# A token stream of 768 KB pieces asked for in pairs, with a finer end and spare products in its last group

## The chip, the cores and the metric

The kernel runs on all 8 NeuronCores of one Trainium2 chip. Every core computes 8 of the 64 batch rows and nothing passes between cores. The metric is device time in microseconds of the slowest core. The profiled execution is a single one; the page is that of its slowest core, core 6. Engines: PE is TensorE, DVE VectorE, ACT ScalarE, POOL GpSimd, SP SyncE, which issues all transfers.

## The reference

The reference is a network of four layers behind a token stage. What matters here is the token stage and the first attention:

```python
# x: (64, 5000); weight: (16, 5000, 128); mask: (5000, 128); bias: (16, 128)
h = einsum("bg,egd->bed", x, weight * mask) + bias        # (64, 16, 128), the L0 token stage
h = h + L0_attn(layernorm(h))      # frequency and time attention, six 128x128 projections
h = h + L0_ffn(layernorm(h))       # 8 experts
...                                # layers 1 to 3: attention or state space, then experts
```

Each core needs the whole weight, 16 x 5000 x 128 floats (41 MB), for its 8 rows of x, so the weight is read by every core. Everything after it has 128 rows (8 batch rows by 16 tokens) on 128 columns.

## The kernel before

The 5000 positions are 39 chunks of 128 partitions and a rest of 8, which is handled apart. The 16 tokens are cut into 4 groups of 4. A chunk of a group is 128 partitions x 4 tokens x 128 columns, 256 KB. Three chunks make a piece: 768 KB, 6 KB a partition, contiguous in memory piece by piece. A group has 13 pieces; the last group's last piece is cut into three pieces of one chunk. So there are 54: group 0 is pieces 0 to 12, group 1 13 to 25, group 2 26 to 38, group 3 39 to 53.

The buffer `BIG` has 8 slots of one piece (`TSLOTS`), piece u in slot u % 8. Three engines walk over the same list of pieces, each in a program of its own:

- SP (`tok_sp`, issuing at L229) waits until the piece 8 places back has been used (semaphore `tok_used`) and issues the load. The loads of the mask (three parts, the last one 1728 KB with 13.5 KB a partition) and of the first pack go in between; behind the last piece come `natf`, two packs and six experts.
- VectorE (`tok_dve`, L266) waits for the piece's semaphore and multiplies the piece by the mask in place.
- TensorE (`tok_pe`, through the helper at L182) waits for the mask operation and does 12 products for a piece (4 tokens x 3 chunks, 24 instructions in the profile, because a product of floats is recorded as two), each with 32 stationary columns of x. They add up in one bank for each group.

The attention of group g - 1 is hidden in the stream of group g. `a0_hidden_pe` and `a0_hidden_dve` are called behind the products or the mask of the piece with index i in its group: at i = 0 VectorE takes the statistics of the finished group and the centred rows; i = 1 and 2 have TensorE's transposition and projections; i = 3 VectorE's scaling of the query (L563 to L568) and row copy (L557); i = 4 to 7 the arguments of the exponentials, with ScalarE's exponentials (L539) between them; and for group 2, i = 9 picks the result and lays bias rows. As each engine runs its own program in order, a piece's products stand behind the hidden work of the piece before.

`keep_warm(n, to)` issues n products of the identity with itself into a bank that nobody reads. In `tok_pe` it is called behind each piece from piece 12 on, with n of 3 or 2, but in the last group only for the first 8 pieces (i below 8).

After the last piece of group 3 the attention of that group runs by itself (`a0_dve`, `a0_pe`, `a0_act`), then the norm and the experts of layer 0, and so on to the end of the program.

Of the kernel before, what the change touches and what calls it, by code (L numbers as in the profile page):

```python
# [15 lines left out]
D = 128  # L16
# [4 lines left out]
GC = G // 128  # L21
GREM = G - 128 * GC
CHUNKS = 3
TSLOTS = 8
GROUPS = 4
ET = T // GROUPS
GROWS = ET * BC
# [68 lines left out]
class Signals(dict):  # L96
# [17 lines left out]
    def done(self, name, n=1):  # L114

        return self[name], n + self.base.get(name, 0)
# [32 lines left out]
def build(nc, a, out):  # L149

    ctx = ExitStack()
    with ctx:
        S = Signals(lambda name: ctx.enter_context(nc.semaphore("s_" + name)))
        done = S.done

        def sb(name, shape, dt=F32):
            return ctx.enter_context(nc.sbuf_tensor(name, shape, dt))
# [3 lines left out]
        def bank(b, c0=0, c1=512, rows=128):  # L161
            return PS[0:rows, b * 512 + c0:b * 512 + c1]
# [5 lines left out]
        for k, p in enumerate(packs):  # L168
            at = 0
# [5 lines left out]
        def W(name, c0=0, c1=None):  # L175
            k, rows, at, cols = where[name]
            return WP[k][0:rows, at + c0:at + (cols if c1 is None else c1)]
# [3 lines left out]
        def mm(o, l, r, start=True, stop=True, **kw):  # L181
            return nc.tensor.matmul(o, l, r, start=start, stop=stop, skip_group_check=True, **kw)  # L182
# [13 lines left out]
        ones1 = sb("ones1", [1, P])  # L196
        BIG = sb("big", [128, TSLOTS * CHUNKS * ET * D])
        SIDE = sb("side", [128, GC * 32])
# [3 lines left out]
        def big(at, n, rows=128):  # L202
            return BIG[0:rows, at:at + n]
# [9 lines left out]
        base = sb("base", [128, D])  # L213
        masks = WP[3][:, 0:GC * D]
        pieces = [(g, c, CHUNKS) for g in range(GROUPS) for c in range(0, GC, CHUNKS)]
        pieces[-1:] = [(GROUPS - 1, c, 1) for c in range(GC - CHUNKS, GC)]
        PIECES = len(pieces)
        first_piece = [min(u for u, p in enumerate(pieces) if p[0] == g) for g in range(GROUPS)] + [PIECES]
        mask_parts = [(0, 3), (3, 12), (12, GC)]
        SLOT = CHUNKS * ET * D  # L220

        def tok_bank(g):
            return 4 + g % 2

        def grows(g):
            return slice(g * GROWS, (g + 1) * GROWS)

        def load(sp, dst, src, name):
            sp.dma_start(dst, src).then_inc(S[name], 16)  # L229

        def tok_sp(sp):
            load(sp, xcols[:, :], a["tok_x"], "tokx_loaded")
            for u, (g, c0, n) in enumerate(pieces):
                s = u % TSLOTS
                for k, (m0, m1) in enumerate(mask_parts):
                    if g == 0 and c0 == max(m0 - 2 * CHUNKS, 0):
                        load(sp, masks[:, m0 * D:m1 * D], a["tok_m"][:, m0 * D:m1 * D], f"mask_loaded{k}")
                if u >= TSLOTS:
                    sp.wait_ge(*done("tok_used", u - TSLOTS + 1))
                at = 128 * ET * D * (g * GC + c0)  # L240
                load(sp, big(s * SLOT, n * ET * D), a["tok_w"][at:at + 128 * n * ET * D].rearrange("(p c) -> p c", p=128),
                     f"tok_loaded{s}")
                if u == 6:
                    load(sp, xrem[:, :], a["tok_xrem"], "pack0")
                    load(sp, natb[:, :], a["a0_natb"], "pack0")
                    load(sp, WP[0][:, :], a["pack0"], "pack0")
            load(sp, natf[:, :], a["a0_natf"], "natf")
            load(sp, WP[1][:, :], a["pack1"], "pack1")
            load(sp, WP[2][:, :], a["pack2"], "pack2")
            for x in range(WSLOTS - 1):  # L250
                expert_load(sp, x)
            sp.wait_ge(*done("tok_masked", PIECES))
            sp.wait_ge(*done("tok_used", PIECES))
            expert_load(sp, WSLOTS - 1)

        def tok_dve(dve, o):
            for u, (g, c0, n) in enumerate(pieces):
                s = u % TSLOTS
                if g == 0:
                    for k, (m0, m1) in enumerate(mask_parts):  # L260
                        if c0 == m0:
                            dve.wait_ge(*done(f"mask_loaded{k}", 16))
                dve.wait_ge(*done(f"tok_loaded{s}", 16 * (u // TSLOTS + 1)))
                w = big(s * SLOT, n * ET * D).rearrange("p (c e d) -> p c e d", e=ET, d=D)
                m = masks[:, c0 * D:(c0 + n) * D].rearrange("p (c d) -> p c d", d=D)
                o.tell(V.tensor_tensor(w, w, m.unsqueeze(2).to_broadcast([128, n, ET, D]), ALU.mult), "tok_masked")  # L266
                if u == 10:
                    dve.wait_ge(*done("pack0", 48))
                    o.tell(V.tensor_tensor(W("rem_w"), W("rem_w"), W("rem_m"), ALU.mult), "rem_masked")
                if u == 12:  # L270
                    dve.wait_ge(*done("rem_sum"))
                    o.tell(V.tensor_tensor(base[:, :], bank(6, 0, 128), W("tok_bias"), ALU.add), "base")
                if g:
                    a0_hidden_dve(dve, o, g - 1, u - first_piece[g])
# [8 lines left out]
        def tok_pe(pe, o):  # L283
            pe.wait_ge(*done("tokx_spread"))
            for u, (g, c0, n) in enumerate(pieces):
                s = u % TSLOTS
                pe.wait_ge(*done("tok_masked", u + 1))
                for k in range(n):
                    for el in range(ET):
                        last = mm(PS[32 * el:32 * el + 32, tok_bank(g) * 512:tok_bank(g) * 512 + D], tokx[:, c0 + k, :],  # L290
                                  big(s * SLOT + k * ET * D + el * D, D), c0 + k == 0, c0 + k == GC - 1, tile_position=(0, 32 * el))
                if u == 11:
                    pe.wait_ge(*done("rem_masked"))
                    o.tell(mm(bank(6, 0, 128), xrem[:, :], W("rem_w")), "rem_sum")
                if u - first_piece[g] == 12 - 9 * (g > 0):
                    pe.wait_ge(*done("base"))
                    last = mm(bank(tok_bank(g), 0, D), W("spread")[grows(g), :], base[grows(g), :], False, False,
                              tile_position=(32 * g, 0))
                o.tell(last, "tok_used")
                if g:  # L300
                    a0_hidden_pe(pe, o, g - 1, u - first_piece[g])
                if u == 12:
                    pe.wait_ge(*done("pack0", 48))
                if u >= 12 and u - first_piece[g] < (8 if g == GROUPS - 1 else CHUNKS * GC):
                    keep_warm(3 if u - first_piece[g] < 4 else 2, bank(0 if u - first_piece[g] < 2 else tok_bank(g + 1), 0, 128))


        def rstd_act(o, var, eps, dst, name):
# [31 lines left out]
        def keep_warm(n, to):  # L340

            for _ in range(n):
                mm(to, W("ident"), W("ident"))
# [18 lines left out]
        def ex_of(g, cc):  # L362
            return Ex_last[cc] if g == GROUPS - 1 else Ex[cc % 2]

# [218 lines left out]
        def a0_hidden_dve(dve, o, g, i):  # L583
            if i == 0:
                a0_var_dve(dve, o, g)
                a0_xc_dve(dve, o, g)
            elif i == 3:
                a0_q_dve(dve, o, g)
                a0_row_dve(dve, o, g)
            elif i == 11 and g < GROUPS - 2:  # L590
                a0_ratio_dve(dve, o, g)
# [137 lines left out]
        def expert_load(eng, x):  # L729
            k, s = kind(x), x % WSLOTS  # L730
            if x >= WSLOTS:
                eng.wait_ge(*done("ffn_down", x - WSLOTS + 1))
            load(eng, slot(x, 0, FCOLS[k]), a[f"ffn{k}"][x - FIRST[k]], f"w_loaded{s}")
# [1314 lines left out]
        @block.sync  # L2048
        def _(sp):
            tok_sp(sp)  # L2050

            half3 = packs_columns[3] // 2
            load(sp, WP[3][:, 0:half3], a["pack3"][:, 0:half3], "pack3")
            for x in range(WSLOTS, FIRST[KINDS]):
                expert_load(sp, x)
                if x == FIRST[2] + WSLOTS - 1:
                    load(sp, WP[3][:, half3:], a["pack3"][:, half3:], "pack3b")
                    load(sp, WP[4][:, 0:packs_columns[4]], a["pack4"], "pack4")
            sp.wait_ge(*done("out_ready"))
            load(sp, out, hN[:, :], "stored")  # L2060
            sp.wait_ge(*done("stored", 16))
# [226 lines left out]
```

## Time and profile before

| | us |
|---|---|
| three runs, median | 354.38 |
| the three runs | 354.38, 341.55, 355.67 |
| the profiled execution, its own time | 340.91 |
| its span on the slowest core (core 6) | 339.0 |
| spans of the 8 cores | 334.9 to 339.0 |

Busy on core 6, share of the span: TensorE 292.6 us (86%), VectorE 214.3 (63%), ScalarE 143.2 (42%), GpSimd 29.5 (9%). HBM reads 76.13 MB. The time of an execution is 1.9 us longer than the span of its slowest core. A busy TensorE isn't TensorE at its peak, since its granted clock has two levels, 2.4 GHz (1.00 in the profile) and 1.2 GHz (0.50).

### The profile page before, as it was taken

Reading aid. Unit: us, or ns where it says so; the run is one execution under the profiler, and the core shown is the slowest. Engines: PE = TensorE matmul, PEld = TensorE weight load, DVE = VectorE, ACT = ScalarE, POOL = GpSimd, SP = SyncE. Lnnn points to the kernel's source line nnn. Section 1 sums busy time; section 2 is a strip of 40 time slices with the busy share of each in tenths; the row PEclk is TensorE's granted clock in tenths of the full one; section 3 lists DMA queues with packets and bytes.
Section 4 is the critical chain, followed back from the end, with each engine's and each line's share of the span. In section 5 each row is a group of like instructions: output and inputs, shape, how many; then the busy total and the mean of one; then the engine's idle time right before and its main releaser. Section 6 shows DMA issues by size and latency. Waiting matters only on the chain.

```text
span 339.0 us, 8020 instructions; the slowest of 8 cores (334.9 to 339.0 us)
## 1 busy us (share of the span) xinstructions
PE 292.6 (86%) x3293; PEld 238.1 (70%) x3293; DVE 214.3 (63%) x459; ACT 143.2 (42%) x417; POOL 29.5 (9%) x56
## 2 busy tenths in 40 slices
PE   0326489998999799799999999999999999999997
PEld 0214358666757565565998799658898976889996
DVE  0446787978977896662566776596388868346122
ACT  2000001620440153025674634691568747547663
POOL 2000000000000000000761013072000000000000
PEclk9999999999999999769999999999999999999999
DMA  7999999999999999999473028990006750005870
GB/s 199 316 339 338 336 332 346 326 342 326 334 322 346 330 341 321 325 326 346 136 207 120 3 82 279 317 362 29 2 0 188 247 189 0 4 2 140 290 256 8
DMA packets 16167, 76.72 MB, mean 226 GB/s; under 512 B 1793, under 2 KB 2433, under 8 KB 15490
## 3 DMA queue, kind: packets, MB, share of 16 engines
q1 hardware_dynamic: 16130, 76.20, 68.9%
q8 instruction: 26, 0.43, 0.5%
q14 instruction: 11, 0.09, 0.1%
HBM read 76.13 MB, written 0.07 MB: 225 GB/s over the span
## 4 chain that ended last, share of the span: by engine, by line
PE 57%; DMA 24%; DVE 12%; ACT 3%; issue 2%; SPq 1%; DVEq 0%; ACTq 0%
PE banks L182 56%; DMA big<-tok_w 24%; DVE big L266 4%; DVE big L1464 1%; SPq L229 1%; ACT big L539 1%; PE banks L351 1%; DVE big L1446 0%; DVE stat L314 0%; ACT big L1867 0%; DVE xT L334 0%; ACT big L803 0%; DVE xN L329 0%; DVE y L1468 0%; ACT weights L539 0%
## 5 line engine op out<-in xcount | busy, mean ns | idle before, releaser
L266 DVE TENSOR_TENSOR big<-big,weights 128x1536 f32<-128x1536 f32 (+1 forms) x54 | 91.0, 1698 | 40.8 <-DMA big<-tok_w 39.9
L182 PE MATMUL banks<-weights 128*128 128x128 f32 (+4 forms) x632 | 87.9, 344 | 0.4 <-ACT weights L539 0.4
L182 PE MATMUL banks<-big,side 128*32 128x128 f32 x1248 | 55.2, 321 | 35.9 <-DVE big L266 35.8
L182 PEld LDWEIGHTS banks<-weights 128*128 128x128 f32 (+2 forms) x632 | 64.4, 180 | 23.7 <-issue 22.1
L182 PEld LDWEIGHTS banks<-big,side 128*32 128x32 f32 x1248 | 37.6, 127 | 48.3 <-DVE big L266 31.3
L310 ACT ACTIVATE stat<-stat,eps 128x1 f32<-128x1 f32 x11 | 3.2, 295 | 87.6 <-DVE stat L315 87.6
L182 PE MATMUL banks<-wslot,hid 128*128 128x128 f32 x280 | 36.9, 276 | 0.5 <-DVE zN L835 0.5
L182 PEld LDWEIGHTS banks<-wslot,hid 128*128 128x128 f32 x280 | 33.9, 192 | 0.9 <-ACT big L807 0.6
L182 PE MATMUL banks<-xT,wslot 128*128 128x128 f32 x240 | 31.4, 277 | 0.1
L182 PEld LDWEIGHTS banks<-xT,wslot 128*128 128x128 f32 x240 | 28.9, 192 | 0.5 <-DVE hid L821 0.3
L803 ACT ACTIVATE hid<-banks,weights 128x128 f32<-128x128 f32 x72 | 20.3, 370 | 8.1 <-PE banks L182 8.1
L835 DVE SCALAR_TENSOR_TENSOR hN<-banks,gate,hN 128x128 f32<-128x128 f32 x27 | 9.5, 351 | 22.3 <-PE banks L182 22.0
L539 ACT ACTIVATE weights<-banks 128x1024 f32<-128x1024 f32 x14 | 13.9, 1024 | 17.5 <-PE banks L182 17.5
L182 PE MATMUL banks<-big 64*64 64x64 f32 (+4 forms) x278 | 18.5, 257 | 1.0 <-DVE big L1458 0.4
L182 PEld LDWEIGHTS banks<-big 64*64 64x64 f32 (+2 forms) x278 | 12.8, 138 | 5.6 <-issue 2.6
L928 POOL TENSOR_TENSOR big<-weights,xN 128x1024 f32<-128x1024 f32 x1 | 2.4, 2356 | 158.1 <-DVE xN L329 158.1
L182 PE MATMUL banks<-big,weights 128*128 128x128 f32 (+5 forms) x100 | 13.0, 300 | 0.4 <-ACT big L539 0.2
L803 ACT ACTIVATE big<-banks,weights 128x128 f32<-128x128 f32 x40 | 11.3, 364 | 3.2 <-PE banks L182 3.2
L182 PEld LDWEIGHTS banks<-big,weights 128*128 128x128 f32 (+5 forms) x100 | 10.4, 169 | 3.1 <-issue 1.7
L826 DVE SCALAR_TENSOR_TENSOR hid<-banks,nb,big 128x128 f32<-128x128 f32 x40 | 11.3, 344 | 1.3 <-ACT big L807 1.0
L182 PE MATMUL banks<-weights,big 64*64 64x64 f32 (+6 forms) x104 | 11.2, 267 | 0.8 <-ACT big L1857 0.4
L796 ACT ACTIVATE hid<-banks,weights 128x128 f32<-128x128 f32 x32 | 9.0, 379 | 3.8 <-PE banks L182 3.8
(383 smaller groups left out, 354.3 us busy)
## 6 DMA issues: line engine op xcount, KB each, us to landing
big<-tok_w SPq DMA_DIRECT2D x51, 768.0 KB, 15.8
wslot<-ffn SPq DMA_DIRECT2D x31, 512.0 KB, 5.3
wslot<-ffn SPq DMA_DIRECT2D x8, 384.0 KB, 4.1
side<-ffn SPq DMA_DIRECT2D x5, 512.0 KB, 5.4
weights<-pack SPq DMA_DIRECT2D x1, 2387.5 KB, 17.0
weights<-pack SPq DMA_DIRECT2D x1, 2387.0 KB, 22.0
weights<-pack SPq DMA_DIRECT2D x1, 2052.5 KB, 21.4
weights<-tok_m SPq DMA_DIRECT2D x1, 1728.0 KB, 15.5
```

What stands on the lines that cost most here:

```text
L182: return nc.tensor.matmul(o, l, r, start=start, stop=stop, skip_group_check=True, **kw)
L229: sp.dma_start(dst, src).then_inc(S[name], 16)
L266: o.tell(V.tensor_tensor(w, w, m.unsqueeze(2).to_broadcast([128, n, ET, D]), ALU.mult), "tok_masked")
L310: o.step(A.activation(dst, var, ACT.Ln, bias=eps[:, 0:1]))
L351: o.tell(nc.tensor.transpose(bank(7, 0, 128), xN[:, :], W("ident")), "ln_turned")
L539: o.tell(A.activation(ex_of(g, cc), PS[:, b0 * 512:(b0 + 2) * 512], ACT.Exp), "a0_exp")
L796: last = A.activation(hid_slot(x)[:, f * 128:(f + 1) * 128], up(x, f), ACT.Relu, bias=W("f0_b1", 4 * e + f, 4 * e + f + 1))
L803: last = A.activation(dst[:, f * 128:(f + 1) * 128], up(x, f), func, bias=W(name, 4 * e + f, 4 * e + f + 1), scale=-1.0 if k == 2 else 1.0)
L826: last = V.scalar_tensor_tensor(out=hid_slot(x)[:, at], in0=up(x, f), scalar=nb2[:, 4 * e + f:4 * e + f + 1], in1=exp_slot(x)[:, at], op0= ...
L835: o.tell_step(V.scalar_tensor_tensor(out=sink, in0=result(x), scalar=g[:, e:e + 1], in1=sink, op0=ALU.mult, op1=ALU.add), "ffn_sum")
L928: o.tell(Q.tensor_tensor(xb[:, :, :], W("f0_b2").rearrange("p (e d) -> p e d", d=D), xN[:, :].unsqueeze(1).to_broadcast([128, 8, D]), ALU. ...
L1464: o.tell(V.tensor_tensor_scan(quarter(dA[c], q), quarter(dA[c], q), bank(4 + q), 0.0, ALU.mult, ALU.add), "a2_scan")
```

## The change

`PAIRED = 44`: pieces 0 to 43 are asked for in pairs (0,1), (2,3) to (42,43), with one transfer and one semaphore for a pair: 1536 KB, 12 KB a partition. The two slots of a pair lie side by side, and on the host the two pieces are put side by side for each partition. SP waits until both slots of a pair are free, VectorE waits for the pair's semaphore before each of its two pieces. Pieces from 44 on are asked for one by one.

The last two pieces of the last group, in place of the last one, are cut into single chunks. There are now 56 pieces, group 3 is pieces 39 to 55, and 50 to 55 hold one chunk each. There are 34 transfers in place of 54.

In the last group, `keep_warm` is also called behind pieces with i of 8 and more, but for the last two pieces: two products behind pieces 47, 48 and 49, one behind each of 50 to 53.

```diff
+PAIRED = 44
...
-        pieces[-1:] = [(GROUPS - 1, c, 1) for c in range(GC - CHUNKS, GC)]
+        pieces[-2:] = [(GROUPS - 1, c, 1) for c in range(GC - 2 * CHUNKS, GC)]
...
+        loads = [(u, u + 2) for u in range(0, PAIRED, 2)] + [(u, u + 1) for u in range(PAIRED, PIECES)]
+        load_of = {u: k for k, (u0, u1) in enumerate(loads) for u in range(u0, u1)}
...
-            for u, (g, c0, n) in enumerate(pieces):
-                s = u % TSLOTS
+            for x, (u, end) in enumerate(loads):
+                g, c0, _ = pieces[u]
+                n = sum(chunks for _, _, chunks in pieces[u:end])
...
-                if u >= TSLOTS:
-                    sp.wait_ge(*done("tok_used", u - TSLOTS + 1))
+                if end > TSLOTS:
+                    sp.wait_ge(*done("tok_used", end - TSLOTS))
                 at = 128 * ET * D * (g * GC + c0)
-                load(sp, big(s * SLOT, n * ET * D), a["tok_w"][at:at + 128 * n * ET * D].rearrange("(p c) -> p c", p=128),
-                     f"tok_loaded{s}")
+                load(sp, big(u % TSLOTS * SLOT, n * ET * D), a["tok_w"][at:at + 128 * n * ET * D].rearrange("(p c) -> p c", p=128),
+                     f"tok_loaded{x % TSLOTS}")
...
-                dve.wait_ge(*done(f"tok_loaded{s}", 16 * (u // TSLOTS + 1)))
+                dve.wait_ge(*done(f"tok_loaded{load_of[u] % TSLOTS}", 16 * (load_of[u] // TSLOTS + 1)))
...
                 if u >= 12 and u - first_piece[g] < (8 if g == GROUPS - 1 else CHUNKS * GC):
                     keep_warm(3 if u - first_piece[g] < 4 else 2, bank(0 if u - first_piece[g] < 2 else tok_bank(g + 1), 0, 128))
+                elif u >= 12 and u < PIECES - 2:
+                    keep_warm(2 if n > 1 else 1, bank(0, 0, 128))
```

## Rows read from the trace of the kernel before

**Rows 1.** Spans and mean granted clock of three of the cores.

```profile
core 3: 338.1 us, clock 0.990
core 6: 339.0 us, clock 0.985
core 7: 335.4 us, clock 0.995
```

**Rows 2.** Stretches of core 6: busy time by engine, clock, DMA share, GB/s.

```profile
core 6: us, PE busy (x) PEld busy (x) DVE busy (x) ACT busy (x) POOL busy (x), PEclk, DMA share, GB/s
14.00:18.00 4.00, 1.51 (x24) 0.99 (x24) 0.49 (x1) 0.00 (x0) 0.00 (x0) 1.00 0.95 326
22.00:62.00 40.00, 29.44 (x410) 21.27 (x411) 29.33 (x27) 3.79 (x15) 0.00 (x0) 1.00 1.00 338
102.00:138.00 36.00, 33.14 (x534) 23.41 (x526) 28.61 (x26) 9.40 (x24) 0.00 (x0) 1.00 1.00 336
140.00:144.00 4.00, 3.07 (x49) 2.52 (x50) 2.90 (x5) 0.00 (x0) 0.00 (x0) 0.50 0.98 305
152.00:156.00 4.00, 3.64 (x40) 1.28 (x32) 0.06 (x1) 3.49 (x4) 0.00 (x0) 1.00 1.05 362
```

**Rows 3.** Timeline of core 6, last group: start, us, instructions [idle before].

```profile
118.42 1.76 DVE L266 TENSOR_TENSOR big<-big,weights 128x1536 f32<-128x1536 f32 x1 [0.93 <-DMA big<-tok_w]
...
120.10 0.29 DVE L563 MAX8 small<-banks 128x8 f32<-128x128 f32 x1
...
122.17 5.10 DVE L266 TENSOR_TENSOR big<-big,weights 128x1536 f32<-128x1536 f32 x3
...
123.99 0.86 PE L182 MATMUL banks<-big,side 128*32 128x128 f32 x24 [0.44 <-DVE big L266]
...
134.91 1.57 PE L182 MATMUL banks<-big,side 128*32 128x128 f32 x48
...
138.37 0.86 PE L182 MATMUL banks<-big,side 128*32 128x128 f32 x24
139.12 3.56 DVE L266 TENSOR_TENSOR big<-big,weights 128x1536 f32<-128x1536 f32 x4 [0.81 <-DMA big<-tok_w]
...
140.93 2.79 PE L182 MATMUL banks<-big,side 128*32 128x128 f32 x48 [1.70 <-DVE big L266]
```

**Rows 4.** Timeline of core 3, last group.

```profile
116.80 0.86 PE L182 MATMUL banks<-big,side 128*32 128x128 f32 x24 [0.88 <-DVE big L266]
...
126.30 0.86 PE L182 MATMUL banks<-big,side 128*32 128x128 f32 x24
...
137.22 1.52 PE L182 MATMUL banks<-big,side 128*32 128x128 f32 x48
...
142.75 0.42 PE L182 MATMUL banks<-big,side 128*32 128x128 f32 x8 [0.25 <-DVE big L266]
```

**Rows 5.** Timeline of core 7, its last products of the token stream.

```profile
141.68 0.43 PE L182 MATMUL banks<-big,side 128*32 128x128 f32 x8 [0.18 <-DVE big L266]
```

**Rows 6.** Stretches of core 3, columns as in rows 2.

```profile
118.00:122.00 4.00, 4.00 (x38) 3.21 (x37) 2.25 (x2) 0.54 (x3) 0.00 (x0) 0.60 1.00 347
144.00:148.00 4.00, 3.22 (x15) 2.37 (x14) 2.36 (x9) 2.03 (x10) 0.00 (x0) 0.76 0.95 308
```

**Rows 7.** Timeline of SP on core 6: the mask's third part, piece 43.

```profile
3.07 0.55 SPq L229 DMA_DIRECT2D weights<-tok_m  x1
...
106.57 0.33 SPq L229 DMA_DIRECT2D big<-tok_w  x1
```

**Rows 8.** DMA issues of core 6 in the stretches around these two: KB, us to landing.

```profile
weights<-tok_m SPq DMA_DIRECT2D x1, 1728.0 KB, 15.5
...
big<-tok_w SPq DMA_DIRECT2D x1, 768.0 KB, 14.1
```

**Rows 9.** Timeline of core 6: spare products, two and three in a row.

```profile
111.78 0.71 PE L182 MATMUL banks<-weights 128*128 128x128 f32 x4
...
122.61 0.94 PE L182 MATMUL banks<-weights 128*128 128x128 f32 x6
```

**Rows 10.** The chain that ended last, core 6: the norm's turn before layer 0's experts.

```profile
161.14 0.34 PE banks L351
```

More of the change, by code:

```diff
@@ L2265 @@
     steps = [(g, c, CHUNKS) for g in range(GROUPS) for c in range(0, GC, CHUNKS)]
-    steps[-1:] = [(GROUPS - 1, c, 1) for c in range(GC - CHUNKS, GC)]
-    shared["tok_w"] = np.concatenate([tw[g, :, c:c + n].reshape(-1) for g, c, n in steps])
+    steps[-2:] = [(GROUPS - 1, c, 1) for c in range(GC - 2 * CHUNKS, GC)]
+    blocks = [tw[g, :, c:c + n].reshape(128, -1) for g, c, n in steps]
+    blocks = [np.concatenate(blocks[u:u + 2], axis=1) for u in range(0, PAIRED, 2)] + blocks[PAIRED:]
+    shared["tok_w"] = np.concatenate([x.reshape(-1) for x in blocks])
     shared["tok_m"] = w["L0_tok_mask"][:rem].reshape(128, GC * D)
```

## The prediction

> **What bounds the kernel now.** I read the spans of the cores first. The time is that of the slowest core, and in the profiled execution that is core 6 with 339.0 us, next core 3 with 338.1; core 7, with no half clock behind its stream, takes 335.4 [rows 1]. Then the busy shares by stretch: in the stretches 22 to 62 and 102 to 138 us the DMA share of core 6 is 1.00 and the rate 338 and 336 GB/s, and nearly all of that is the token stream [rows 2]. So the stream's bytes set when the last data is there.
>
> The timeline of the last group (pieces 39 to 53) shows a second chain beside it. In TensorE's program the hidden attention of group 2 lies between the products of the pieces, so it goes from piece to piece in step. On core 6 piece 42 is masked as it lands at 118.42; VectorE then does its part of the attention (from MAX8 at 120.10 until 122.17) and masks piece 43; the products of piece 43 start at 123.99, as that mask ends [rows 3]. From there to the products of pieces 47 and 48 (134.91) it is 10.92 us, on core 3 as well (126.30 to 137.22) [rows 3, 4]. Both cores have the same 10.92 us, though their landings differ, so this stretch is the chain TensorE to ScalarE and back, not the data. Piece 49 follows 3.46 us later on core 6, when the context is picked and the bias rows are laid. In the end both meet: on core 6 piece 50 and the three single chunks are masked from 139.12 to 142.68, and the last product ends at 143.72 [rows 3]. The chain would have been done some 2 us before that. It is nearly late, and this decides the forecast.
>
> After the last product nothing depends on the token stream any more. Core 7 takes 335.4 - 142.1 = 193.3 us from there to its end, core 3 338.1 - 143.2 = 194.9, core 6 339.0 - 143.7 = 195.3 [rows 1, 3 to 5]. The excess of 1.6 and 2.0 us is TensorE's clock: the granted clock is 0.50 on core 6 from 140 to 144 us (1.2 GHz instead of 2.4) and 0.76 on core 3 from 144 to 148 [rows 2, 6]. Before it fell on core 6 TensorE was waiting for masks between the last pieces.
>
> **Pairs, transfer side.** 44 pieces of 768 KB become 22 requests of 1536 KB, 12 KB a partition. Bytes, order and queue stay the same. SP saves 22 issues of 0.33 us [rows 7], all of them hidden: SP issues far ahead of what lands. What a 12 KB row costs the stream isn't in this trace. The nearest row of that length is the 1728 KB mask request (13.5 KB a partition), issued at 3.07 and landed 15.5 us later; in the stretch in which it moves, 14 to 18 us, the rate is 326 GB/s against 336 to 338 for the pieces [rows 2, 7, 8]. Behind the stream, the pack with 9 KB a partition moves at 305 (140 to 144 us) and experts with 4 KB at 362 (152 to 156) [rows 2]. No order by length can be seen. I take 0, as the closest row is within 3% and sits beside the ramp of the start. The bounds: pieces 2 to 43 are 42 x 0.79 MB = 33 MB, 98 us at 337 GB/s. At 318 this is 5.9 us more, at 305 10.3 us more, at 362 6.8 us less.
>
> SP's wait is the second transfer question: a pair is asked for when both of its slots are free, so its first half goes out one piece (2.36 us) later, and the pieces free their slots up to 2.3 us later (below). All later loads queue behind that wait on SP. Piece 43 is in the queue for 14.1 us [rows 8], of which only 2.36 are its own transfer: some 11 us of other data lie ahead of it. Less 4.7, some 6 are left. I cost the wait at nothing; were that cover gone, each pair would cost what is missing.
>
> **Pairs, the waiting side.** This is the cost. The first half of a pair can be masked only once the second half has landed too, then both masks run in a row. In group 3 the pairs are (38,39), (40,41), (42,43). Piece 43 lands on core 6 at 106.57 + 14.1 = 120.7 [rows 7, 8]. So mask 42 runs from 120.7 to 122.5, VectorE's attention part takes the 2.07 us that it takes now (120.10 to 122.17), mask 43 ends at 122.5 + 2.07 + 1.76 = 126.3 against 123.99 now: a slip of 2.3 us. The parts before it (statistics after piece 39, the projections after piece 41) slip by no more, since the landing of 39 and 41 is masked 1.76 us later and TensorE has gaps of 0.9 us there (core 3, before piece 40) [rows 4]. On core 3 the half clock in its earlier part (0.60 from 118 to 122) [rows 6] has the chain behind the data, so the data's delay costs less. Its products of piece 40 start at 116.80 [rows 4] and would wait for the landing of 41 (VectorE masks it at once today, at 116.7) and one more mask, 118.5. I take a slip of 1.7 us for core 3, bounds 0 (the chain is late anyway) and 2.3 (core 6).
>
> The row shows that piece 42 is usable at 118.42, as it has its own semaphore. The Trainium skill (DMA: Bandwidth & Descriptors, "Why a DMA increments its semaphore by 16 and not by 1") says that only the full count of 16 means that the data is there; an intermediate value tells nothing about which bytes have landed. That speaks against merging. If halves could be seen separately, the sum below would be 1.7 us less.
>
> **Spare products.** Behind pieces 47, 48, 49 two each, behind four of the six single chunks one each: 10. One costs 0.94 - 0.71 = 0.23 us at full clock (three take 0.94, two 0.71) [rows 9]. Four of them stand behind 47 and 48, two behind 49, four in the tail. Were data the limit, a gap like the 1.7 us before piece 50 on core 6 [rows 3] would hide them. With the chain late they are all on the path: 10 x 0.23 = 2.3 us. What they give back is the clock: no half clock at 140 on core 6, worth the 2.0 us above, but that is spent on a core which then no longer ends last.
>
> **Single chunks.** Three more splits. VectorE pays 4 x 0.6 for a row of single chunks against 1.76 for three in one, so about nothing; the last mask can end 0.6 us earlier (six masks 0.6 apart from 138.3 reach 142.1, and now it is 142.68) [rows 3]. Hidden behind the chain, so 0. Their slots make the last request wait for piece 47 instead of 45, on core 3 until 138.9 + 0.8 = 139.7. It lands 3 us later, before its products are due. The loads behind it (natf, two packs, six experts) start at about 140 on SP instead of 131. They are 5.5 MB, 16 us at 337 GB/s, so all are there by 159; the turn of the norm ahead of the expert stage stands at 161.1 on core 6 now [rows 10] and will be later. I take 0; were they late, the stage would wait by as much.
>
> **The sum**, core 3: products of piece 43 at 126.3 + 1.7 = 128.0; + 10.9 = 138.9 for piece 47; + 3.3 (3.46 on core 6 with half clock at its end) + 4 x 0.23 = 143.1 for piece 49; + 0.8 + 0.5 = 144.4; six single chunks 2 x 0.86 and four spare ones 0.9 make 147.0, against 143.2 now. With 193.3 us behind it that is 340.3. The clock may still fall behind the stream as on core 3 now (1.6 us, I count 0.6): 340.9. Core 6 would end at 145.3 + 193.3 = 338.6. Outside the span lie 340.91 - 339.0 = 1.9 us, so 342.8 us stands against the 340.91 of the profiled execution: +1.9 us. The profiled execution stands by the lowest of the three runs (341.55); the other two are at 354.38 and 355.67, and no row says at which of these levels the next median falls. A difference carries over: 354.38 + 1.9 = 356.3 us.
>
> **Rivals.** (a) The slip is absorbed: landings and chain meet so that data stays the limit. For it: the chain is done 2 us early on core 6 now. Then the half clock goes and little else: core 3's last product at 143.2, plus 193.3 and 0.6, is 337.1, a gain of 1.9 us: 352.5.
> (b) Larger requests move faster. For it only that 362 GB/s has been reached at all [rows 2]; against it, those were the shortest rows. 6.8 us less, with the 1.9: 349.5. The Trainium skill (DMA: Bandwidth & Descriptors, "Measured") has as a rule to batch to 1 MiB or more for at least 75% of peak. By its table 1 MB goes at 341 GB/s and 16 MB at 425. The trace doesn't bear it out: requests lie in a queue, and the DMA share is 1.00 already.
> (c) Long rows move slower, the case on the other side. The place is the stream from 18 us on, the price 5.9 us at 318 GB/s and 10.3 at 305, on top of the 1.9: 362.2 and 366.6. It is slower by over 2% from 320 GB/s down. For it: 326 with 13.5 KB rows and 305 with 9 KB rows.
> (d) The spare products don't keep the clock and the gaps between pairs, now wider, let it fall in the stream more often; half clock in the chain costs 2 us. Then 358.3.
>
> **How the numbers follow.** My forecast, with (d) as its upper part, 0.64; (a) 0.19; (b) 0.05; (c) 0.12. The range has to take in both levels of the runs. At the lower level these cases give 338 for (a) to 346; at the upper one 352 to 360. With (c) at its mild end I set 338 to 360. A measurement of this kernel tells about 2% from no change. Faster by more than that needs (b) beyond its price: 0.05. Slower by more: 0.12. Within: 0.83.
>
> **What would show it.** In the profile after: products of piece 43 on most cores 2 us later, at 126 to 128; still 10.9 us to piece 47; the last product at 145 to 147 with no wait for the transfer before it; DMA rate 330 to 338 from 22 to 62 us; no 0.50 clock between 140 and 146. It is wrong if masks of the last chunks still come after a wait for the transfer and the products right behind them, or if the rate from 22 to 62 us lies outside 325 to 345.

## The result, and the profile after

The changed kernel is slower: the ratio of its time to that of the kernel before is 1.0194 with a 95% interval of 1.0117 to 1.027. The interval leaves open whether it is slower by more than 2%. Forecast was +1.9 us, or 1.0055, which lies below the interval. The medians are 349.97 us (344.92 to 362.96, seven runs) against 354.38 before (338.12 to 356.26, seven runs), and they point the wrong way.

In some executions of either kernel the cores of one die run some per cent longer at a lower clock; 354.38 is such an execution and 349.97 is not, and the ratios, times and mean core spans in this document leave such executions and dies out. The kernel before then takes 341.55, 338.12 and 340.26 us, the changed one 349.97, 346.15, 346.63 and 344.92. A "mean core span" below is the mean over the cores, beside the same mean for the kernel before on the same chip.

The spans of the cores come first, as they did before [rows 1]. The profiled execution took 349.97 us.

```profile
core 0: 340.6 us, clock 0.955
core 1: 342.6 us, clock 0.965
core 2: 339.8 us, clock 0.960
core 3: 348.1 us, clock 0.926
core 4: 341.0 us, clock 0.995
core 5: 342.8 us, clock 0.965
core 6: 342.2 us, clock 0.950
core 7: 339.3 us, clock 0.965
```

Two things are to be seen. Every core is slower than the slowest was before (core 6 with 339.0), and core 3 stands 5.3 us above the next. These are two losses with different causes. The common one shows on core 7, whose last group had full clock. Its timeline (start, us, instructions, idle before) answers to rows 3 to 5:

```profile
119.60 1.76 DVE L270 TENSOR_TENSOR big<-big,weights 128x1536 f32<-128x1536 f32 x1 [0.72 <-DMA big<-tok_w]
...
121.33 0.30 DVE L569 MAX8 small<-banks 128x8 f32<-128x128 f32 x1
...
125.22 0.86 PE L183 MATMUL banks<-big,side 128*32 128x128 f32 x24
...
136.14 0.86 PE L183 MATMUL banks<-big,side 128*32 128x128 f32 x24
136.94 0.71 PE L183 MATMUL banks<-weights 128*128 128x128 f32 x4
...
139.78 0.69 DVE L270 TENSOR_TENSOR big<-big,weights 128x512 f32<-128x512 f32 x1 [1.32 <-DMA big<-tok_w]
...
142.32 0.43 PE L183 MATMUL banks<-big,side 128*32 128x128 f32 x8
142.67 0.49 PE L183 MATMUL banks<-weights 128*128 128x128 f32 x2
143.09 0.43 PE L183 MATMUL banks<-big,side 128*32 128x128 f32 x8
...
145.41 0.65 PE L183 MATMUL banks<-big,side 128*32 128x128 f32 x16
```

Piece 42 is masked at 119.60, the attention part starts with MAX8 at 121.33, the products of piece 43 start at 125.22, those of piece 47 at 136.14: 10.92 us, as before. Then the spare products (x4 and x2, two records each) alternate with the token products until 146.06. The last mask starts at 139.78, 6.3 us before the end: no product waits for data any more. Before, this core ended at 142.11 [rows 5]. Its chain of waits has a single entry from the first product of piece 43 to the last one:

```profile
125.22 20.88 PE banks L183 x310
```

So all this time the chain is TensorE's own program, with no wait for VectorE, ScalarE or data in it.

Core 3 has the second loss. The stretches of the span (busy time by engine, clock, DMA share, GB/s), then its chain of waits:

```profile
22.00:62.00 40.00, 25.09 (x339) 17.73 (x340) 26.42 (x20) 1.23 (x6) 0.00 (x0) 0.53 1.00 337
62.00:102.00 40.00, 39.04 (x595) 27.08 (x594) 34.31 (x35) 14.62 (x37) 0.00 (x0) 1.00 0.96 314
102.00:138.00 36.00, 32.91 (x434) 23.82 (x433) 28.80 (x27) 8.53 (x22) 0.00 (x0) 0.81 0.94 320
122.00:134.00 12.00, 12.00 (x100) 9.69 (x104) 9.36 (x11) 3.65 (x14) 0.00 (x0) 0.50 0.99 339
```

```profile
106.11 12.04 DMA big<-tok_w
...
118.25 1.77 DVE big L270
...
120.06 34.82 PE banks L183 x420
```

From 122 to 134 us TensorE is busy all the time at a granted clock of 0.50, which is 1.2 GHz. From 120.06 on the chain is TensorE alone for 34.82 us. Its products of piece 43 start at 133.08, piece 47 at 144.92 (11.84 us, 0.92 of them clock), and the last product ends at 154.83.

The whole difference between the two profiled executions adds up when each core's span is cut at the same places. The means of the eight cores:

| part | before | after | difference |
|---|---|---|---|
| start of piece 43's products | 124.83 | 127.85 | +3.0 |
| from there to piece 47's | 10.92 | 11.04 | +0.1 |
| from there to the last product | 6.69 | 9.92 | +3.2 |
| from there to the end | 193.71 | 193.25 | -0.5 |
| span | 336.15 | 342.05 | +5.9 |

Without core 3 the first row is 124.62 and 127.10, +2.5. The third row is the telling one: before, it ranged from 5.49 to 8.81 us, by how late the last data was; after, it is 9.92 on every core. A stretch of the same length on all cores is one that no transfer decides. The last row gives back the half clock behind the stream that cores 3 and 6 had [rows 1, 6].

### The profile page after: what moved, and what is told of

Its sections match the earlier page's. It is cut to its first block, busy times and chain, and to the rows that moved or that the text cites. A ratio compares the mean times of both kernels' runs of the same rounds, so it can differ in the third digit from the quotient of the medians.

```text
span 348.1 us, 8042 instructions; the slowest of 8 cores (339.3 to 348.1 us)
## 1 busy us (share of the span) xinstructions
PE 298.9 (86%) x3313; PEld 242.4 (70%) x3313; DVE 212.8 (61%) x461; ACT 143.0 (41%) x417; POOL 29.4 (8%) x56
## 4 chain that ended last, share of the span: by engine, by line
PE 63%; DMA 18%; DVE 11%; ACT 3%; issue 2%; SPq 1%; DVEq 0%; ACTq 0%
PE banks L183 62%; DMA big<-tok_w 18%; DVE big L270 4%; DVE big L1470 1%; SPq L232 1%; ACT big L545 1%; PE banks L357 0%; DVE stat L320 0%; DVE big L1452 0%; ACT big L1873 0%; ACT stat L316 0%; DVE xT L340 0%; DVE xN L335 0%; ACT big L809 0%; DVE y L1474 0%
## 5 line engine op out<-in xcount | busy, mean ns | idle before, releaser
L270 DVE TENSOR_TENSOR big<-big,weights 128x1536 f32<-128x1536 f32 (+1 forms) x56 | 89.6, 1640 | 46.2 <-DMA big<-tok_w 45.9
L183 PE MATMUL banks<-weights 128*128 128x128 f32 (+5 forms) x652 | 94.1, 348 | 0.4 <-ACT weights L545 0.4
L183 PE MATMUL banks<-big,side 128*32 128x128 f32 x1248 | 56.9, 326 | 37.9 <-DVE big L270 37.7
L183 PEld LDWEIGHTS banks<-weights 128*128 128x128 f32 (+2 forms) x652 | 68.7, 184 | 25.4 <-issue 23.3
```

## The experiments

The first question was which of the three parts costs what. Theory: late first halves of the pairs and spare products in the path. Rivals: the longer rows or SP's wait, and the finer cut.

**e1_pairs.** Pairs alone, with the old end and no spare products.

```diff
-        pieces[-2:] = [(GROUPS - 1, c, 1) for c in range(GC - 2 * CHUNKS, GC)]
+        pieces[-1:] = [(GROUPS - 1, c, 1) for c in range(GC - CHUNKS, GC)]
...
-                elif u >= 12 and u < PIECES - 2:
-                    keep_warm(2 if n > 1 else 1, bank(0, 0, 128))
```

> Pairs alone: the old end (only the last piece in single chunks) and no spare products. Theory (the cost is two parts, the pairs' late first half and the spare products in TensorE's program): products of piece 43 start at 125 to 128 us as in the changed kernel, 10.9 us later piece 47's; the last product 5.8 us behind that, so 142 to 145; the clock is at half level in much of 22 to 60 us as in the changed kernel; ratio to the kernel before 1.005 to 1.010. Rival (the spare products are the whole cost): ratio 1.000, last product at 142. Rival (12 KB rows or SP's wait starve the stream): ratio 1.015 and more, with piece 43 landing later than 121 us.

Measured: ratio 1.0072 (1.0031 to 1.0113); mean core span 336.83 against 335.17. Core 0:

```profile
119.52 1.76 DVE L270 TENSOR_TENSOR big<-big,weights 128x1536 f32<-128x1536 f32 x1 [0.68 <-DMA big<-tok_w]
...
121.28 0.30 DVE L567 MAX8 small<-banks 128x8 f32<-128x128 f32 x1
...
125.17 0.86 PE L183 MATMUL banks<-big,side 128*32 128x128 f32 x24
...
136.10 1.52 PE L183 MATMUL banks<-big,side 128*32 128x128 f32 x48
...
138.13 1.35 PE L183 MATMUL banks<-natb,ones 1*128 1x128 f32 x6
139.42 2.17 PE L183 MATMUL banks<-big,side 128*32 128x128 f32 x72
```

Piece 43 starts at 125.2 to 127.9 on the eight cores, a mean of 126.41 and 1.6 above the kernel before. The chain to piece 47 is 10.9 us again. From piece 47 to the last product it is 136.10 to 141.59 on core 0, 5.49 us, and TensorE waits for nothing in it: the chain has become the limit here, and this is the shortest that stretch can be. It is 5.49 on four of the eight cores and 5.70 to 6.84 on the others, three of which wait 0.6 to 1.0 us for the mask of piece 50. The mean of this stretch is 5.9 us against 6.7 before, so a part of the slip is absorbed. The pairs cost about 0.7%.

**e9_gate.** SP waits as for a pair, but each piece stays a request of its own with its own semaphore; old end, no spare products.

```diff
-                load(sp, big(u % TSLOTS * SLOT, n * ET * D), ..., f"tok_loaded{x % TSLOTS}")
+                for v in range(u, end):
+                    load(sp, big(v % TSLOTS * SLOT, n * ET * D), ..., f"tok_loaded{v % TSLOTS}")
...
-                dve.wait_ge(*done(f"tok_loaded{load_of[u] % TSLOTS}", 16 * (load_of[u] // TSLOTS + 1)))
+                dve.wait_ge(*done(f"tok_loaded{s}", 16 * (u // TSLOTS + 1)))
```

> SP waits for both slots of a pair as in the changed kernel, but asks for the two pieces with two requests of 768 KB, each with its own semaphore; old end, no spare products. It keeps the gate of the pair and takes away the merged landing and the 12 KB rows. Theory (the slip is the first half waiting for the second to land): products of piece 43 back at 123.4 to 126.3, ratio 1.000 to 1.003, less than e1_pairs. Rival (SP's later gate is the cost): the same ratio and the same start of piece 43 as e1_pairs.

Measured: ratio 1.0005 (0.995 to 1.006); mean core span 335.44 against 335.17. Core 6:

```profile
117.51 1.76 DVE L271 TENSOR_TENSOR big<-big,weights 128x1536 f32<-128x1536 f32 x1 [0.88 <-DMA big<-tok_w]
...
119.19 0.29 DVE L568 MAX8 small<-banks 128x8 f32<-128x128 f32 x1
...
121.26 5.13 DVE L271 TENSOR_TENSOR big<-big,weights 128x1536 f32<-128x1536 f32 x3
123.07 0.86 PE L183 MATMUL banks<-big,side 128*32 128x128 f32 x24 [0.18 <-DVE big L271]
```

Mask 42 runs as piece 42 lands, and piece 43 starts at 123.07; on six cores it is 122.8 to 124.7, on two with half clock ahead of it 127.3. The later requests cost nothing that these runs resolve. What costs is the merged request: the mean start of piece 43's products is 126.41 with it and 124.60 without. The intervals of the two ratios overlap a little, so this rests on the starts as much as on the ratios. The two kernels differ in the row length too, 12 KB against 6 KB, but not in the rate: from 22 to 62 us all cores move 333 to 340 GB/s in e1_pairs and 335 to 342 here. The Trainium skill (DMA: Bandwidth & Descriptors, "Why a DMA increments its semaphore by 16 and not by 1") allows only the full count as a sign that data is there. No run here reads a lower count; the two runs show what it costs to have one count for two pieces.

**e7_p38.** Pairs for pieces 0 to 37 only, new cut of the end, no spare products.

```diff
-PAIRED = 44
+PAIRED = 38
...
-                elif u >= 12 and u < PIECES - 2:
-                    keep_warm(2 if n > 1 else 1, bank(0, 0, 128))
```

> Pairs only for pieces 0 to 37, so the last group and the piece before it are asked for one by one; the new end, no spare products. Theory (what costs is the slip of the last group's attention, not the pairs as such): products of piece 43 at 123 to 126, ratio 0.998 to 1.003. Rival (pairs slow the stream or the clock in groups 0 to 2, and that arrives at the end): ratio 1.006 and more, like the pairs alone.

Measured: 341.4 and 339.33 us against 339.2, 339.21 and 340.19 (too few for a ratio); mean core span 335.99 against 335.24. Piece 43 starts at 124.2 to 125.9. Seven of its cores show half clock at some time between 21 and 60 us, where the first pairs are, and their last products end at 140.6 to 143.3 all the same. So pairs ahead of the last group are nearly free. What costs is the last group's three: e3_nospare below is this kernel with them, and its mean core span is 337.97.

**e2_end.** The other half of the change: new cut and ten spare products, no pairs.

```diff
-PAIRED = 44
+PAIRED = 0
```

> No pairs (every piece asked for by itself), the new end with six single chunks and ten spare products. Theory: products of piece 43 at 123.4 to 126.3 as in the kernel before; from piece 47's products to the last product 9.9 us, so the end at 144 to 147; no wait for the transfer before it; ratio 1.008 to 1.015. Rival (the pairs are the whole cost, spare products hide in gaps): last product at 142 to 143, ratio 1.000.

Measured: ratio 1.0096 (1.0059 to 1.0134); mean core span 338.61 against 335.17. Core 0:

```profile
136.44 0.86 PE L183 MATMUL banks<-big,side 128*32 128x128 f32 x24
...
142.62 0.42 PE L183 MATMUL banks<-big,side 128*32 128x128 f32 x8
142.97 0.49 PE L183 MATMUL banks<-weights 128*128 128x128 f32 x2
143.39 0.43 PE L183 MATMUL banks<-big,side 128*32 128x128 f32 x8
...
145.71 0.64 PE L183 MATMUL banks<-big,side 128*32 128x128 f32 x16
```

Piece 43 is back at 123.3 to 125.5, and the stretch behind piece 47 is 9.92 us on every core, as in the changed kernel (136.44 to 146.35 here). So this stretch belongs to the new end. From one single chunk to the next it is 0.77 us (142.62 to 143.39), where nine chunks in a row take 2.17, or 0.24 each: a spare product there costs 0.53. The two ratios together, 0.72% and 0.96%, make 1.7% of the 1.94%, which is the same within their intervals.

**e3_nospare.** The changed kernel without the spare products, to part them from the finer cut.

```diff
-                elif u >= 12 and u < PIECES - 2:
-                    keep_warm(2 if n > 1 else 1, bank(0, 0, 128))
```

> The changed kernel without the ten spare products. Theory: from piece 47's products to the last one 5.8 to 6.5 us in place of 9.9; ratio 1.006 to 1.010, so 1 to 1.3% of the 1.9% go. Rival (the clock needs them): half clock between 138 and 150 us on several cores and a ratio no better than 1.015.

Measured: a single time, 342.41 us, so no ratio; mean core span 337.97 against 335.17, which is 1.1 us above e1_pairs. Core 5:

```profile
143.50 1.95 PE L183 MATMUL banks<-big,side 128*32 128x128 f32 x64
145.49 0.69 DVE L270 TENSOR_TENSOR big<-big,weights 128x512 f32<-128x512 f32 x1 [3.46 <-DMA big<-tok_w]
146.24 0.43 PE L183 MATMUL banks<-big,side 128*32 128x128 f32 x8 [0.78 <-DVE big L270]
```

Here the last chunk does wait for its transfer, on four of the eight cores. Its request went out at 141.1 us, when piece 47's products had freed the slot, and landed 4.4 us later. The stretch behind piece 47 is no longer for that: 5.95 us in the mean against 5.93 in e1_pairs, where some cores wait for piece 50 instead. What e3_nospare has more stands elsewhere. In the two profiles 0.8 us of it is behind the last product: core 1, 2 and 7 show half clock at 147 to 152 us and take 194.8 to 194.9 us to the end instead of 193.25, as this run's rival expected of some cores, and two others take 194.1. The rest is ahead of piece 47, where core 4 alone lost 1.6 us to half clock at 126 us. So in this one profile the finer cut without spare products costs 0.8 us behind the stream, and its late last request is not what costs.

**e8_cut.** The finer cut alone: no pairs, no spare products.

```diff
-PAIRED = 44
+PAIRED = 0
...
-                elif u >= 12 and u < PIECES - 2:
-                    keep_warm(2 if n > 1 else 1, bank(0, 0, 128))
```

> No pairs and no spare products, only the finer cut of the end (six single chunks). Theory (the cut is worth up to 0.6 us of masking and costs nothing): last product at 140.5 to 143, ratio 0.998 to 1.001. Rival (the last request, which waits for piece 47's slot, lands late): the last product waits for the transfer and comes after 143; ratio 1.003 or more.

Measured: 338.1 and 340.62 us against 339.2, 339.21 and 340.19; mean core span 335.55 against 335.24, which so few runs don't separate from nothing. The last product ends at 139.8 to 141.9, earlier than in the profile before (141.6 to 143.7), but of the six cores without half clock behind the stream five need 193.8 to 194.2 us from there. Core 6, layer 0's experts; first SP and TensorE in its timeline, then a piece of its chain of waits:

```profile
162.20 10.91 SPq L232 DMA_DIRECT2D wslot<-ffn  x6
...
170.74 1.13 PE L183 MATMUL banks<-xT,wslot 128*128 128x128 f32 x8 [0.70 <-DMA wslot<-ffn]
```

```profile
162.20 8.40 DMA wslot<-ffn
```

The expert asked for at 162.20 lands 8.40 us later and TensorE waits 0.70 us for it. In the kernel before core 7 asks for the same expert at 162.39, and it lands in 4.7 us:

```profile
wslot<-ffn SPq DMA_DIRECT2D x1, 512.0 KB, 4.7
```

From 162 to 166 us the DMA share is 0.99 here and 0.75 there. The loads behind the stream were asked for some 6 us later than on this core before (136.92 against 130.85 for `natf`), so they are still in the queue. Four of the eight cores wait 0.3 to 0.7 us for this expert, and none did before.

**e10_gap.** The kernel before with two spare products behind piece 49 only, where core 6 had its gap of 1.7 us.

```diff
+                elif u == first_piece[GROUPS - 1] + 10:
+                    keep_warm(2, bank(0, 0, 128))
```

> The kernel before with two spare products behind piece 49 alone, in the gap in which TensorE waits for the mask of piece 50. Theory (spare products are free only where TensorE waits for data, and may save the half clock at 140 us): ratio 0.995 to 1.001, no half clock between 138 and 144. Rival (any spare product in the last group is in the path): ratio 1.002 to 1.004.

Measured: no time that can be compared, so no ratio; mean core span 335.27 against 335.24. From piece 47 to the last product it is 6.27 us on seven cores and 6.74 on core 4, within what the kernel before has (5.49 to 8.81). The same 6.27 on seven cores says that the two products do lie in the chain, at 0.39 us each above 5.49. On no core did the clock fall at 140 us, where three of eight did in the profile before, but one fell at 144.8. That these two products keep the clock is not shown. The spans show no cost, as the chain had that much slack.

The second question was the price of a spare product, 0.23 us in the forecast.

**e5b_six.** No pairs, new cut, and only the six spare products behind pieces 47 to 49.

```diff
-                elif u >= 12 and u < PIECES - 2:
-                    keep_warm(2 if n > 1 else 1, bank(0, 0, 128))
+                elif u >= 12 and n > 1:
+                    keep_warm(2, bank(0, 0, 128))
```

> No pairs, the new end, and only the six spare products behind pieces 47, 48 and 49; the four behind single chunks are left out. Theory (a spare product costs 0.33 us behind a large piece and 0.49 alone behind a single chunk): from piece 47's products to the last product 9.92 - 4 x 0.49 = 8.0 us. Rival (the four hide between the masks): 9.9 us as with ten.

Measured: a single time, 345.07 us, against 342.75, 341.24, 344.17 and 342.18 for the kernel before on the same chip; mean core span 338.79 against 338.30. From piece 47 to the last product 7.69 us on every core. Six spare products thus cost 7.69 - 5.49 = 2.20 us, 0.37 each, and the four behind single chunks 9.92 - 7.69 = 2.23, 0.56 each. Both prices are above the forecast's. The stretch is 0.3 us shorter than this run expected, as the four that were left out cost 0.56 each and not 0.49.

Core 7 of this kernel shows one thing more (columns as in rows 2):

```profile
118.00:130.00 12.00, 12.00 (x103) 9.54 (x104) 8.02 (x10) 3.65 (x14) 0.00 (x0) 0.50 0.99 321
```

It has half clock for over 12 us in the last group, and its piece 43 starts at 131.36, 4.7 us above the mean of the other seven, as core 3 of the changed kernel did. This kernel has no pairs.

**e11_together.** As e2_end, but the four single ones stand together behind piece 53.

```diff
-                elif u >= 12 and u < PIECES - 2:
-                    keep_warm(2 if n > 1 else 1, bank(0, 0, 128))
+                elif u >= 12 and (n > 1 or u == PIECES - 3):
+                    keep_warm(2 if n > 1 else 4, bank(0, 0, 128))
```

> No pairs, the new end, ten spare products as in e2_end, but the four of the single chunks stand together behind piece 53. Theory (a spare product alone pays for changing between column-tiled and full products and back, some 0.25 us, beside its 0.23): 4 x 0.23 + 0.25 = 1.2 us in place of 1.96, so 9.2 us from piece 47's products to the last one. Rival (0.49 is the price of each product wherever it stands): 9.9 us.

Core 7:

```profile
143.34 1.08 PE L183 MATMUL banks<-big,side 128*32 128x128 f32 x32
144.35 1.16 PE L183 MATMUL banks<-weights 128*128 128x128 f32 x8
145.44 0.64 PE L183 MATMUL banks<-big,side 128*32 128x128 f32 x16
```

Measured: 8.92 us behind piece 47 on every core; no ratio, mean core span 340.39 against 338.30. The same four products cost 8.92 - 7.69 = 1.23 us together and 2.23 spread. The difference is three places of change fewer, about 0.33 us for each. The token products use 128*32 of the array, the spare ones 128*128 (the tiling of a product). The Trainium skill (TensorEngine Tiling (Array Packing), "Key Properties") says that changing the tiling mode drains TensorE. The trace agrees in that the price goes by the number of changes, not only by the number of products.

At each such place the bank changes as well. That is not what costs: the kernel before has three projections in a row in one tiling and into three different banks (3, 2 and 7), and they take the 0.94 us that three spare products into one bank take [rows 9]. Core 7:

```profile
119.76 0.94 PE L182 MATMUL banks<-weights 128*128 128x128 f32 x6
```

The third question: if the chain from piece 43 to 47 is the limit, shortening it must help, and more in the changed kernel than without pairs. The spare products which both kernels already had behind pieces 43 to 46 lie in it.

**e14_after_short.** The changed kernel with those left out (the ten new ones stay).

```diff
-                if u >= 12 and u - first_piece[g] < (8 if g == GROUPS - 1 else CHUNKS * GC):
+                if u >= 12 and u - first_piece[g] < (4 if g == GROUPS - 1 else CHUNKS * GC):
...
-                elif u >= 12 and u < PIECES - 2:
+                elif u >= 12 and u < PIECES - 2 and u - first_piece[g] >= 8:
```

> The changed kernel, all of it, without the eight keep-warm products behind pieces 43 to 46. Theory (in the changed kernel that chain alone sets the end, the transfer has slack): everything behind it moves by the whole 2 us, from 1.019 to about 1.013. Rival (the transfer or the clock is what is late): the ratio stays at 1.019.

Measured: ratio 1.0127 (1.0015 to 1.0239), mean core span 342.15 against 338.30. From piece 43 to 47 it is 8.8 to 9.2 us in place of 10.92, the stretch behind stays at 9.92. The ratio is 0.7% below that of the changed kernel, 2.3 us, which is about the 1.9 us taken out of the chain. But the intervals overlap widely, so the gain rests on the stretches and not on the ratios.

The eight products thus cost 0.22 to 0.26 us each, close to the forecast's price. A part of their time comes back as waits for ScalarE's exponentials, which now stand in the chain of waits; core 5:

```profile
128.59 1.03 ACT weights L545
```

**e13_short.** The best that the runs pointed to: no pairs, new cut, neither the ten new nor those spare products.

```diff
-PAIRED = 44
+PAIRED = 0
...
-                if u >= 12 and u - first_piece[g] < (8 if g == GROUPS - 1 else CHUNKS * GC):
+                if u >= 12 and u - first_piece[g] < (4 if g == GROUPS - 1 else CHUNKS * GC):
...
-                elif u >= 12 and u < PIECES - 2:
-                    keep_warm(2 if n > 1 else 1, bank(0, 0, 128))
```

> No pairs, the new cut, no spare products, and the eight keep-warm products behind pieces 43 to 46 of the last group left out too. Theory (they lie in the chain between TensorE and ScalarE that decides the last group together with the data): 8.9 us from piece 43's products to piece 47's in place of 10.92, the last request is issued 2 us earlier and the end is set by the transfer, last product at 140.5 to 141.5; ratio 0.996 to 0.999. Rival (they only fill waits for ScalarE, or the clock falls without them): 10.9 us, or half clock between 125 and 140 us and a ratio above 1.001.

Core 3:

```profile
141.63 1.37 DVE L270 TENSOR_TENSOR big<-big,weights 128x512 f32<-128x512 f32 x2 [0.18 <-DMA big<-tok_w]
142.38 0.43 PE L183 MATMUL banks<-big,side 128*32 128x128 f32 x8 [0.45 <-DVE big L270]
143.05 0.43 PE L183 MATMUL banks<-big,side 128*32 128x128 f32 x8 [0.25 <-DVE big L270]
```

Measured: a single time, 341.51 us; mean core span 337.82 against 338.30. The last product ends at 143.1 to 144.8 us, later than expected; on this chip piece 43 starts at 125.5 to 128.4. The chain is 8.8 to 9.1 us, and now TensorE waits for the masks of the last chunks and these for the data: the transfer is the limit again, and half clock behind the stream comes back on four cores. Some 0.5 us may be gained, which these runs don't separate from nothing. No version tried beats the kernel before by a measured margin.

## Why the prediction was wrong

The direction and the places were forecast, the size was not: +1.9 us against +1.94% of about 340, or 6.6 us. By its own steps:

**Transfer rate, costed at 0: right.** From 22 to 62 us core 3 moves 337 GB/s, and core 6 and 7 340, against 335 to 338 on these three before, with rows twice as long. Rivals (b) and (c) are out.

**SP's wait, costed at 0: right for the pairs**, as far as e9_gate resolves it (1.0005, up to 1.006). From 102 to 138 us the changed kernel moves 305 to 326 GB/s at a DMA share of 0.91 to 0.97, so its queue does run short there. In e1_pairs, with the same pairs and the old cut, it is 331 to 341 at 0.99 and 1.00, and in e3_nospare, with the new cut and no spare products, 304 to 322 at 0.89 to 0.95: it is the finer cut's requests that wait for later slots. The last mask still starts 4.4 to 6.3 us before the last product ends.

**Slip of the pairs, 2.3 and 1.7 us: right.** +2.5 us on the seven cores without the long half clock, +1.6 in e1_pairs, and nothing once each piece has its own semaphore. No gain from absorbing it, so rival (a) is out.

**Chain to piece 47, 10.9 us: right in size, wrong in what it is.** The prediction calls it the chain from TensorE to ScalarE and back. In the profiles of the kernel before and of the changed one TensorE has no wait of over 0.15 us in it, on any core: it is TensorE's own program, with eight spare products. ScalarE comes into it only when these are taken out (e14_after_short). Nothing in the sum hangs on this, but it is why half clock lengthens the stretch (11.84 us on core 3).

**Spare products, "10 x 0.23 = 2.3 us": this is the step that failed.** That they all lie on the path was right; their price was not. It was taken from products of one kind in a row [rows 9], where the third adds 0.23. Set among products of another tiling they cost 0.37 (two behind a piece) and 0.56 (one behind a chunk): 2.20 + 2.23 = 4.4 us, 2.1 more than forecast. In the forecast's sum for core 3 the way from piece 47 to the last product was 147.0 - 138.9 = 8.1 us; it is 9.9, and the 2.1 us show as 1.8 since the sum had the other products there 0.3 us too dear.

**The finer cut and the loads behind it, costed at 0: not quite right in itself, hidden here.** Without the spare products TensorE waits 0.3 to 1.1 us for the last chunk on four cores (e3_nospare) and 0.3 to 0.7 us for an expert on four (e8_cut). The forecast had all loads there by 159 us; in e8_cut the DMA share is still 0.99 from 162 to 166. In the changed kernel the spare products cover both. The prediction also counts 4 x 0.6 us of masks for three single chunks; by rows 3 it is 3 x 0.6, so its "about nothing" holds.

**Clock, rival (d): right in part, too small.** That the spare products don't keep the clock is wrong, as the next item shows; that it falls more often in the stream, and that this costs in the chain, is right. It was priced at 2 us and put between the forecast and 358.3. On core 3 half clock lasts from 121.5 to 135.1 us, in the very stretch where the chain has no slack: its piece 43 starts 6.0 us later than the mean of the other seven, its chain is 0.9 us longer, and the time is that of the slowest core. Half clock there is no new thing (core 3 had 0.60 from 118 to 122 before [rows 6]), but before the chain had some slack (the stretch behind piece 47 took 6.69 us in the mean where 5.49 is the least), and now it has none. What made it four times as long on this core is not settled. In three other profiles with pairs there it lasts 3 to 7 us, while two kernels without the merged requests have long ones: core 7 of e5b_six over 12 us, and core 2 of e9_gate has 0.50 from 116 to 124 us. So a long one doesn't need the pairs. In the other three executions of the changed kernel the slowest core stood at 343.1 to 344.8 us.

**Half clock behind the stream, counted at 0.6: gone.** All eight cores need 193.2 to 193.3 us from the last product. In the five kernels with six or ten spare products behind piece 47 (the changed one, e2_end, e5b_six, e11_together, e14_after_short) no core of 40 has its clock fall between 138 and 153 us. In the seven without any (the kernel before, e1_pairs, e3_nospare, e7_p38, e8_cut, e9_gate, e13_short) it falls on 17 of 56. So the products do keep the clock, though in e1_pairs it fell on no core without them. It is worth 0.5 us on the mean core for 4.4 us of work, of which 3.2 show.

Put together, against a forecast of 342.8 us and 346.9 in the mean of the four times: the forecast's steps give a core without clock falls 124.6 (piece 43 before, mean of seven) + 2.3 + 10.9 + 8.1 + 193.3 = 339.2 us; the seven cores' mean span is 341.2. Of these 2.0 us the spare products' price is 1.8. The other large part of the miss is the slowest core, for which the forecast's 340.9 allowed 0.6 us of clock and which stood 2 to 7 us above that: over the four executions it is 3.6 us above the mean core, where the forecast has 1.7. So the spare products' price and the slowest core each explain about 2 us. Some 0.9 us more comes from the starting point: the forecast counts from 340.91, and the three times of the kernel before average 339.98.

## What to carry to other kernels

Take the price of a filler product from a place where it stands among the same neighbours, and count the changes of tiling beside the products. Merging two requests into one makes the first half as late as the second: do it where the consumer is behind the data, not where a chain through other engines starts from that data. When a chain loses its last slack, each clock fall that was hidden before counts in full on the slowest core.

## What the runs showed of the hardware that was not expected

- The price of one 128x128 float32 product on TensorE at full clock: 0.23 us as the third in a row [rows 9], 0.31 as one of four together, 0.37 as one of two, 0.53 to 0.56 alone between 128*32 products. A change of bank without a change of tiling adds nothing (0.94 us for three products in either case).
- From 22 to 62 us rows of 12 KB a partition move at 337 to 340 GB/s and rows of 6 KB at 335 to 339, in requests that stand in one queue.
- With pairs, seven of the eight cores of the changed kernel show half clock at some time between 21 and 60 us, against two before. From 22 to 62 us core 3 has a mean clock of 0.53 with a DMA share of 1.00, so it keeps up with the data there; in the last group half clock costs. What made the clock fall is not tested. Ahead of its fall at 22.5 us TensorE had waited for the second pair; core 3, timeline:

```profile
16.00 3.08 PE L183 MATMUL banks<-big,side 128*32 128x128 f32 x48 [16.00 <-DVE big L270]
...
25.48 0.87 PE L183 MATMUL banks<-big,side 128*32 128x128 f32 x12 [6.40 <-DVE big L270]
```
